# Sums of squares and the scaling of the rows moved to other steps of a software pipeline in a recommendation tower

**Trace summary.** One profiled execution on the slowest core, in us unless ns is written; L12 is line 12 of the kernel. 1 busy time (PEld: TensorE's weight loads), 2 busy tenths in 40 slices (PEclk: granted clock), 3 DMA queues, 4 the chain that ended last, 5 costly groups with the idle time before them and its releaser, 6 DMA issues.

```text
span 750.6 us, 11685 instructions
## 1 busy us (share of the span) xinstructions
PE 572.6 (76%) x4327; PEld 403.7 (54%) x4327; DVE 439.3 (59%) x806; ACT 333.5 (44%) x731; POOL 393.9 (52%) x420
## 2 busy tenths in 40 slices
PE   1257776777877877886887878877888789769888
PEld 1235454554655655645555556645566556546557
DVE  4178675576646754675654846666565756657500
ACT  1134444454444454543534553644535554445413
POOL 6466566565645565564555656565656655551000
PEclk9998999799999999998999999998999999999999
DMA  7611111111010110111010110112011110101000
GB/s 242 237 23 23 38 27 37 25 25 40 20 40 21 42 37 23 36 24 50 22 38 22 33 46 22 39 23 56 20 39 24 32 32 22 42 20 29 12 10 1
DMA packets 28153, 29.89 MB, mean 40 GB/s; under 512 B 9785, under 2 KB 20545, under 8 KB 27713
## 3 DMA queue, kind: packets, MB, share of 16 engines
q0 software_dynamic: 13312, 13.66, 8.1%
q1 hardware_dynamic: 14456, 15.29, 6.5%
q10 hardware_dynamic: 328, 0.20, 0.1%
HBM read 23.01 MB, written 0.01 MB: 31 GB/s over the span
## 4 chain that ended last, share of the span: by engine, by line
PE 28%; ACT 21%; issue 18%; another core or an unknown queue 17%; DVE 15%; DMA 1%; SPq 1%; ACTq 0%
ACT sq L662 10%; PE bank_t L430 4%; PE bank_h L442 4%; PE bank_y L416 3%; DVE ssum L970 3%; PE bank_m L465 3%; DVE tt L980 3%; ACT zbig L675 3%; PE bank_m L526 3%; PE bank_u L405 3%; PE bank_z L430 3%; PE bank_g L391 2%; ACT us L654 2%; DVE var L939 1%
## 5 line engine op out<-in xcount | busy, mean ns | idle before, releaser
L314 POOL DMA_INDIRECT emb<-in_tables,ids x416 | 393.7, 946 | 286.5 <-issue 113.1
L970 DVE TENSOR_REDUCE ssum<-sq 128x32 f32<-128x1024 f32 x64 | 78.1, 1220 | 156.4 <-ACT sq L662 150.4
L662 ACT ACTIVATE sq<-tt 128x512 f32<-128x512 f32 x128 | 129.4, 1117 | 3.8 <-DVE tt L963 2.4
L442 PE MATMUL bank_h<-wz,zr 128*128 128x512 f32 x192 | 99.1, 635 | 6.4 <-issue 3.8
L405 PE MATMUL bank_u<-mix_w,emb 128*128 128x192 f32 (+4 forms) x512 | 90.8, 325 | 7.2 <-issue 3.9
L416 PE MATMUL bank_y<-us,proj 64*128 64x512 f32 x256 | 75.1, 664 | 22.8 <-issue 11.7
L405 PEld LDWEIGHTS bank_u<-mix_w,emb 128*128 128x128 f32 x512 | 83.9, 207 | 11.4 <-issue 6.5
L391 PE MATMUL bank_g<-gram_w,embt 128*128 128x128 f32 x416 | 65.2, 298 | 29.5 <-ACT embt L644 23.2
L963 DVE TENSOR_TENSOR tt<-bank_y,biasc 128x512 f32<-128x512 f32 x128 | 82.1, 682 | 7.4 <-remote 6.4
L980 DVE TENSOR_TENSOR tt<-tt,bank_z 128x1024 f32<-128x1024 f32 x64 | 78.1, 1220 | 2.2
L391 PEld LDWEIGHTS bank_g<-gram_w,embt 128*128 128x128 f32 x416 | 55.8, 205 | 36.0 <-ACT embt L644 26.8
(11 more groups left out here) (121 smaller groups left out, 677.8 us busy)
## 6 DMA issues: line engine op xcount, KB each, us to landing
emb<-in_tables,ids POOLq DMA_INDIRECT x416
zs<-zbig SPq DMA_DIRECT2D x62, 40.5 KB
zs<-zbig SPq DMA_DIRECT2D x62, 36.0 KB
dense<-in_dense SPq DMA_DIRECT2D x8, 256.0 KB
wfull<-in_wfull SPq DMA_DIRECT2D x1, 2048.0 KB
wz<-in_wrows SPq DMA_DIRECT2D x1, 1536.0 KB
w<-in_w SPq DMA_DIRECT2D x1, 1280.0 KB
zs<-zbig SPq DMA_DIRECT2D x62, 16.5 KB
```

What stands on the lines that cost most here:

```text
L314: pool.indirect_dma_start(emb[:, e, t, D * a:D * a + D], None, x_in["tables"], bass.IndirectOffsetOnAxis(ap=ids[:, col:col + 1], axis=0),) ...
L442: mm = pe.matmul(bank_h[:, :], zr[:, s, :], wz[:, s, :], start=(s == 0), stop=(s == SLOTS - 1))
L662: A(sq[:, GRP * a:GRP * a + GRP, :].rearrange("p (q w) v -> p q v w", w=WIDE), tt[:, u % 2, q0:q0 + n, C0:ZC, :], ACT.Square).then_inc(sq_ ...
L970: dve.tensor_reduce(ssum[:, h % 2, :], sq[:, :, :], AX.X, ALU.add).then_inc(ssum_ok, 1)
```

**Starting point.**

- median of 3 runs: 756.81 us
- profiled execution, its own time: 752.47 us
- its span: 750.6 us
- TensorE busy: 572.6 us (76%)
- VectorE busy: 439.3 us (59%)
- GpSimd busy: 393.9 us (52%)
- ScalarE busy: 333.5 us (44%)

**Reference program.**

```python
e = jnp.stack([tbl_f[ids[:, f]] for f in range(26)], axis=1)      # 2048 x 26 x 64, gathered rows
x = layer_norm(dense_t @ Wd.T, gd, bd)                            # 2048 x 128
y = layer_norm(jnp.einsum('bnd,ed->bne', e, Ws), gs, bs)          # 26 vectors of 128 a sample
y = jnp.einsum('bne,pn->bep', y, Wsi)                             # mixed into 32
y = layer_norm(y, gsi, bsi)                                       # over the 32: the sums of squares
T = jnp.concatenate([x[:, None, :], jnp.swapaxes(y, 1, 2)], axis=1)   # 33 vectors of 128
Z = jnp.einsum('bnd,bmd->bnm', T, T)                              # pairwise products
z = layer_norm(Z[:, TRIL_I, TRIL_J] @ Wl.T, gl, bl) * mask        # 512, 384 of them kept
h = jnp.concatenate([z, dense_t], axis=1)
h = jnp.maximum(h @ W_top1 + b_top1, 0.0)
h = jnp.maximum(h @ W_top2 + b_top2, 0.0)
out = h @ W_top3
```

**Change tried.** On VectorE the scaling of the 32-vector rows (`scale_t`) moves one step on, from lag 3 to lag 4, and the sum of squares (`sum_s`) moves from the end of the step with lag 2 to the start of the step with lag 3, right behind `scale_t` and ahead of the work on the gathered rows. On ScalarE the copy of the mixed sums (`mixed_out`) now stands ahead of the root (`root_s`). The products and their copy go from lag 3 to lag 4, and all later stages shift by one step, so that the loop has one step more. No operation, shape or buffer is changed; two waits with a distance in chunks are counted one chunk wider.

```diff
--- before.py
+++ after.py
@@ -83,14 +83,14 @@
     return out
 
 
-TURN_AT, GRAM_AT, SCALE_AT, MIX_AT, PROJ_AT, CHAIN_AT, PROD_AT, ZOUT_AT = 1, 1, 1, 2, 2, 2, 3, 3
-XCOL_AT, SUMCOL_AT, MOVE_AT, FLAT_AT, TURNZ_AT, GAINZ_AT = 2, 3, 6, 8, 11, 12
-TOP1_AT, TOP2_AT, TOP3_AT = (17, 18, 19), 23, 24
+TURN_AT, GRAM_AT, SCALE_AT, MIX_AT, PROJ_AT, CHAIN_AT, PROD_AT, ZOUT_AT = 1, 1, 1, 2, 2, 2, 4, 4
+XCOL_AT, SUMCOL_AT, MOVE_AT, FLAT_AT, TURNZ_AT, GAINZ_AT = 3, 4, 7, 9, 12, 13
+TOP1_AT, TOP2_AT, TOP3_AT = (18, 19, 20), 24, 25
 LAST = NSUP - 1
 TAIL = 8 * LAST + 7
-LAST1_AT, LAST2_AT, LAST3_AT = (TAIL + 6, TAIL + 7), (TAIL + 7, TAIL + 8), (TAIL + 8, TAIL + 9)
-RELU1_AT, RELU2_AT = (TAIL + 7, TAIL + 8), (TAIL + 8, TAIL + 9)
-STEPS = TAIL + 11
+LAST1_AT, LAST2_AT, LAST3_AT = (TAIL + 7, TAIL + 8), (TAIL + 8, TAIL + 9), (TAIL + 9, TAIL + 10)
+RELU1_AT, RELU2_AT = (TAIL + 8, TAIL + 9), (TAIL + 9, TAIL + 10)
+STEPS = TAIL + 12
 
 
 def chunk(s, lag):
@@ -114,26 +114,26 @@
 def x_of(s, part):
     if s == part:
         return 0
-    i = sup(s, part - 4)
+    i = sup(s, part - 3)
     return i if i else None
 
 
 def top1_of(s, part):
-    if s == TAIL + (3, 3, 4)[part]:
+    if s == TAIL + (4, 4, 5)[part]:
         return LAST - 1
     j = sup(s, TOP1_AT[part])
     return j if j is not None and j < LAST - 1 else None
 
 
 def top2_of(s):
-    if s == TAIL + 5:
+    if s == TAIL + 6:
         return LAST - 1
     j = sup(s, TOP2_AT)
     return j if j is not None and j < LAST - 1 else None
 
 
 def top3_of(s):
-    if s == TAIL + 6:
+    if s == TAIL + 7:
         return LAST - 1
     j = sup(s, TOP3_AT)
     return j if j is not None and j < LAST - 1 else None
@@ -148,7 +148,7 @@
 
 def flat_of(s):
     if s > TAIL:
-        return {TAIL + 1: (NU - 2, (0,)), TAIL + 2: (NU - 2, (1, 2)), TAIL + 5: (NU - 1, (0, 1, 2))}.get(s)
+        return {TAIL + 2: (NU - 2, (0,)), TAIL + 3: (NU - 2, (1, 2)), TAIL + 6: (NU - 1, (0, 1, 2))}.get(s)
     for piece in range(3):
         u = unit(s, FLAT_AT + piece)
         if u is not None:
@@ -157,14 +157,14 @@
 
 
 def turn_z_of(s):
-    if s > TAIL:
-        return {TAIL + 3: NU - 2, TAIL + 6: NU - 1}.get(s)
+    if s > TAIL + 1:
+        return {TAIL + 4: NU - 2, TAIL + 7: NU - 1}.get(s)
     return unit(s, TURNZ_AT)
 
 
 def gains_z_of(s):
-    if s > TAIL + 1:
-        return {TAIL + 5: NU - 2, TAIL + 7: NU - 1}.get(s)
+    if s > TAIL + 2:
+        return {TAIL + 6: NU - 2, TAIL + 8: NU - 1}.get(s)
     return unit(s, GAINZ_AT)
 
 
@@ -307,7 +307,7 @@
                     after(pool, turned, 4 * u + c - 1)
                     for part, (t0, t1) in enumerate(HALVES[c]):
                         if part == 1:
-                            after(pool, z_done, NR * (4 * u + c - 4) + 1)
+                            after(pool, z_done, NR * (4 * u + c - 5) + 1)
                         for t in range(t0, t1):
                             for a in range(2):
                                 col = 2 * TILES * u + 2 * t + a
@@ -377,7 +377,7 @@
                 e, (t0, t1) = u % EB, GROUPS[k]
                 pe.wait_ge(emb_in[e][k], 16 * 2 * (t1 - t0) * (u // EB + 1))
                 after(pe, embt_ok, 4 * u + k)
-                after(pe, zc_ok, NR * (4 * u + k - 2))
+                after(pe, zc_ok, NR * (4 * u + k - 3))
                 for t in range(t0, t1):
                     mm = pe.transpose(bank_t[:, P * (t - t0):P * (t - t0) + P], emb[:, e, t, :], eye[:, :])
                 mm.then_inc(turned, 1)
@@ -793,12 +793,12 @@
                 c = chunk(s, GRAM_AT)
                 if c:
                     rows_out(*c)
+                c = chunk(s, PROJ_AT)
+                if c:
+                    mixed_out(*c)
                 c = chunk(s - 1, CHAIN_AT)
                 if c:
                     root_s(*c)
-                c = chunk(s, PROJ_AT)
-                if c:
-                    mixed_out(*c)
                 u = unit(s - 2, MOVE_AT)
                 if u is not None:
                     z_rows(u)
@@ -823,7 +823,7 @@
                 a = half_of(s, RELU2_AT)
                 if a is not None:
                     last_relu2(a)
-                if s == TAIL + 10:
+                if s == TAIL + 11:
                     last_store()
                 i = x_of(s - 1, 1)
                 if i is not None:
@@ -1015,9 +1015,12 @@
                                   ALU.subtract, ALU.mult).then_inc(zn_ok, 1)
 
             for s in range(STEPS):
+                c = chunk(s - 2, CHAIN_AT)
+                if c:
+                    scale_t(*c)
                 c = chunk(s - 1, CHAIN_AT)
                 if c:
-                    scale_t(*c)
+                    sum_s(*c)
                 late(s)
                 u = turn_z_of(s)
                 if u is not None:
@@ -1037,8 +1040,6 @@
                     add_bias(*pj)
                 if se:
                     scale_e(*se)
-                if pj:
-                    sum_s(*pj)
 
 
 def order():
```

**After the run.** Slower: a run takes 3.2% more time than it did.

The change made the kernel slower: 773.23 us (769.2 to 781.31) against 755.9 us, a ratio of 1.0319 with a 95% interval of 1.0253 to 1.0385.

The account below looks back on a forecast made before the run. It took VectorE's loop of waits to hold the kernel back, and TensorE to set the time once they were gone: 757 - 54 + 8 = 711 us, given as 712 us, range 685 to 742 us.

Parts of the forecast that it names:

- VectorE's wait for the squares, 2.6 us a step, vanishes: VectorE idles 2.6 us a step ahead of the sum, for ScalarE's squares of the same step; this should nearly vanish.
- The wait ahead of the reciprocal, 0.7 us a step, vanishes too: VectorE idles 0.7 us a step ahead of the reciprocal, for ScalarE's root; this should nearly vanish.
- TensorE's idle 1.4 us a step, ahead of the products and of the projection, hangs on these waits of VectorE, and two thirds of it come back: TensorE's waits ahead of products and projection, 1.4 us a step, hang on VectorE's loop; about two thirds should return.
- 0.9 us a step ahead of the products is a wait for VectorE's scaling: TensorE's waits ahead of the products, 15.5 + 10.3 us over 28 steps, were counted as hanging on VectorE's loop.
- TensorE's wait of 0.5 us ahead of the projection comes back: TensorE's waits ahead of the projection, 10.3 + 3.7 us over 28 steps, were counted as hanging on the same loop.
- The clock stays at 0.97: TensorE, busy 8.5 us a step, was taken at a granted clock of 0.97.
- The strongest case for a slower kernel: Denser TensorE drops to clock 0.91, 0.6 us a step more; saved waits return elsewhere: about 800 us; slower end 0.07.
- About 0.9 us a step is saved: In the steady part each step gets 0.9 us shorter, 54 us over some 60 steps.
- The added step costs 8 us at the end: The added step of latency at the kernel's end gives back perhaps 8 us, less than one full step.

Follow-up runs that it names:

- the first experiments: Changed kernel with ScalarE's copy of the mixed sums behind the root again: 760.37 us; kernel before with that copy ahead of the root: 751.06 us.

**Why the prediction was wrong.**

It said 712 us, in a range from 685 to 742 us; the kernel took 773.2 us, 2.5% to 3.9% more than before by the interval.

**The main cause.** With the scaling and the sums a step on and ScalarE's copy of the mixed sums ahead of the root, TensorE's idle time grows and gathers in long gaps, in which VectorE and ScalarE stand still too. From 180 us to 680 us the trace has one in every fourth step, twelve of them, with 3.2 to 8.7 us of idle TensorE; the clock goes down to 1.2 GHz behind each. Before, the same stretch has four gaps over 3 us, the longest 5.6 us. The gaps cost twice. TensorE stands idle longer, 193.8 us after and 178.0 us before in the two profiles. And the same matmuls take longer at the low clock, 588.9 us after and 572.6 us before. Of the 32.1 us between the profiles each is about half; the profiled execution after lies above most of the timed ones, so the 32.1 us are more than the typical loss, and how that one splits isn't known.

The low clock's share is shown by an experiment. With 35 idle matmuls put into the gaps of the changed kernel, 30 us of work more on TensorE, the time went down from 773.2 to 763.2 us (3.2% over the kernel before became 1.5%), and the clock of the profile went up from 0.906 to 0.937. Its other matmuls took 572.3 us, as long as before the change, while filling and idle time together were 190.7 us. So the filling gave back the longer matmuls, and the longer standing still stayed.

The timed runs fit this in the clock. The time at 1.2 GHz, 2 x (1 - clock) x span, rose from 72 to 147 us between the two profiles, and from 90 to 137 us between the medians of the timed runs, whose clock was 0.940 before (in the call with the first experiments) and 0.911 after. The ratio of these clocks, 1.032, is as large as the measured loss, but the clock isn't all of it: the low clock lengthens only what TensorE does meanwhile, and with the sum freed from the squares in the kernel before, the profile had a clock of 0.922 and the kernel was no slower.

On a row: at 449.1 us in the kernel after, the next in TensorE's order was the projection, which waited 8.71 us for ScalarE's copy, and the copy 9.06 us for the mix, whose last matmul had ended in the records at 447.13 us. The Trainium skill, on the page TensorE: Matmul & The Clock Gate, section "HAM oscillation — how this bites in real kernels", describes matmuls in bursts with waits for transfers between them, each burst starting at the low clock again; the trace agrees for these common waits, with a clock of 1.00 ahead of the gap at 403.5 us and 0.53 in the 6 us behind it.

**Step by step.**

- *VectorE's wait for the squares, 2.6 us a step, vanishes.* Right: 74.1 us became 2.5 us between 300 and 600 us.
- *The wait ahead of the reciprocal, 0.7 us a step, vanishes too.* Wrong: it rose from 23.3 to 46.6 us. Of these 13.2 us are booked to ScalarE's copy of the products, and 33.4 us to nothing; but the longest of those ended at 407.44 us, 0.10 us behind the end of that same copy, which had itself waited 6.10 us behind TensorE's products.
- *TensorE's idle 1.4 us a step, ahead of the products and of the projection, hangs on these waits of VectorE, and two thirds of it come back.* This is the step that failed: none came back. The wait ahead of the products stayed (0.92 us a step before, 0.86 us after), and the one ahead of the projection doubled (0.5 us before, 1.0 us after). Nor does freeing the sum alone win anything: in the kernel before, with VectorE summing the rows themselves and nothing shifted, the sum waited 0.0 us and the reciprocal behind it 99.5 us, where the two had waited 97.4 us; the kernel took 751.4 us, 0.7% less. There VectorE waited for TensorE by way of ScalarE, which takes the root behind the copies of the products, the squares and the copy of the turned rows. As the root still stood behind the squares, that run alone doesn't clear the squares; the changed kernel does it better, where the sum hardly waits for them and no time came back.
- *Of that, 0.9 us a step ahead of the products is a wait for VectorE's scaling.* Wrong: most of it is TensorE's own. In the kernel before a pause of 0.76 us is booked to the scaling, which had ended 0.11 us ahead of the weight load; in the kernel after the same pause is 0.76 us where the scaling had ended 3.91 us ahead, and so it is in 54 of the 57 steps whose products start at the full clock. In the 7 steps where they start at the half clock it is 1.50 us, so it runs with TensorE's clock. The timelines of before and, below it, of after:

```profile
398.82 1.22 DVE L980 TENSOR_TENSOR tt<-tt,bank_z 128x1024 f32<-128x1024 f32 x1
...
400.15 0.55 PEld L430 LDWEIGHTS bank_z<-tt 128*64 128x64 f32 x16 [0.76 <-DVE tt L980]
```
```profile
417.79 1.22 DVE L980 TENSOR_TENSOR tt<-tt,bank_z 128x1024 f32<-128x1024 f32 x1
...
422.92 0.55 PEld L430 LDWEIGHTS bank_z<-tt 128*64 128x64 f32 x16 [0.76 <-issue]
...
459.82 0.97 PEld L430 LDWEIGHTS bank_z<-tt 128*64 128x64 f32 x16 [1.50 <-issue]
```

- *TensorE's wait of 0.5 us ahead of the projection comes back.* Wrong: it went from 14.3 to 26.3 us, as the long gaps end there in every other case.
- *The clock stays at 0.97.* Wrong, and worth about half of the loss. The strongest case for a slower kernel did name a lower clock, but for a denser TensorE (0.6 us a step). TensorE was no denser, 75.50 to 79.93 us in 100; the clock fell behind gaps.
- *About 0.9 us a step is saved.* Wrong: a step took 11.5 us between 300 and 600 us, 0.8 us more. Four steps without a gap took 9.5 us each, beside the forecast of 9.8 us and the 10.7 us of before, but the gap that follows them is part of the round, so this is no saving.
- *The added step costs 8 us at the end.* Too much: from the end of the last mix to the end of the kernel it was 51.8 us before and 53.4 us after.

**Which part of the change.** The order on ScalarE alone left the time as it was (ratio 0.9998, 0.995 to 1.0046), with one gap over 3 us between 180 and 680 us. The shift without the order gave 760.4 us (1.0112, 0.9997 to 1.0228) and seven such gaps. Both together cost 3.2% and have twelve, so most of the loss comes of the two meeting. It doesn't hang on TensorE's load: with 6 of the 16 product matmuls of a step left out the changed kernel took 733.6 us and the old one 720.3 us, ratios of 0.9773 and 0.9562 to the kernel before, so 2.2% apart.

**What stays open.** Why the release of a finished mix or product group comes so late, up to 10 us behind the end that the records give. The Trainium skill, page Perfetto Trace Analysis, section "Summary: the profiler window per engine type", has TensorE's end as an estimate with the propagation of its semaphores outside of it; the trace agrees that records and releases part, 0.04 us at 410.49 us and 10.05 us at 447.13 us, but nothing shows what fills the time. Neither was it tried what makes the gaps come in step with the units. The trace has one more thing that comes once a unit, in every fourth step: the 12 transfers that move a finished unit's products, issued over some 10 us. Six of the twelve gaps begin while they are issued (the one at 449.1 us, with the issue from 445.40 us on), and the other six end where the issue starts, as the transfers wait for the same late copy. Whether the transfers hold the releases back in the first six was not tested. The filling shows that TensorE has room for other work in the gaps, not what would end them.

**What to carry to other kernels.**

A wait that is booked on one engine may only be where that engine meets another's pace: take the wait away by itself, as with the sum of the rows in place of the squares (751.4 us against 754.8 us), before a pipeline is deepened for it, look whether it turns up one instruction later, and look too what still stands ahead of that instruction in its engine's order. Compare the pause ahead of an instruction where its operand is just in time and where it is early; what stays the same can't be won. On TensorE it counts how the idle time is spread as well as how much there is: between the two profiles the longer idle time cost some 16 us, and the low clock, which stood behind each long gap, another 16 us in longer matmuls.

**What the runs showed of the hardware.**

Idle matmuls whose results are thrown away made a kernel faster: 35 of them, 30 us of work at the full clock, took it from 773.2 to 763.2 us, as they stood in gaps. A matmul whose record has ended may release its reader only much later: ScalarE's copy began 0.04 us behind the recorded end of the mix in 31 of the 54 steps in which it stood waiting, but 10.05 us behind the mix that ended at 447.13 us, while TensorE ran only the Gram matmuls. And TensorE paused 0.76 us ahead of the products at the full clock and 1.50 us at half clock, also where the operand had been ready for almost 4 us.
